# Attention values by column-strip matmuls, and DMA requests spread over the steps

**Profile.** How to read it: one execution, slowest core, us unless ns; L and a number is a source line. 1 busy time by engine, 2 the same in 40 slices (tenths; PEclk the granted TensorE clock), 3 DMA queues, 4 the chain that set the end, 5 groups by cost and what they waited for, 6 DMA issues and landing times.

```text
span 295.1 us, 6710 instructions
## 1 busy us (share of the span) xinstructions
PE 240.3 (81%) x2191; PEld 216.1 (73%) x2192; DVE 163.6 (55%) x616; ACT 127.7 (43%) x395; POOL 88.1 (30%) x101
## 2 busy tenths in 40 slices
PE   8897898686798799868615999999999999999300
PEld 8874587465796478646504999999999999999300
DVE  4298887976339868796784125252434343432244
ACT  1378578652256937864320242424232323333004
POOL 5000370035710037003472023232524242424413
PEclk9999999995599869997656799999999999999955
DMA  7999999999992000000322112313132323231363
GB/s 243 292 329 330 348 346 189 188 193 200 211 312 73 0 0 0 0 0 0 105 75 72 32 17 41 56 28 56 29 56 30 53 39 45 42 41 15 41 213 107
DMA packets 26492, 32.79 MB, mean 111 GB/s; under 512 B 2239, under 2 KB 22913, under 8 KB 26476
## 3 DMA queue, kind: packets, MB, share of 16 engines
q1 hardware_dynamic: 21190, 27.80, 36.0%
q0 software_dynamic: 4080, 3.97, 9.4%
q10 hardware_dynamic: 1206, 0.83, 0.9%
HBM read 18.95 MB, written 13.64 MB: 110 GB/s over the span
## 4 chain that ended last, share of the span: by engine, by line
PE 50%; DVE 25%; ACT 8%; issue 6%; DMA 6%; POOL 4%; SPq 1%; DVEq 0%; ACTq 0%; POOLq 0%
PE ps L985 21%; PE ps L993 15%; DVE sb_big L605 7%; PE ps L849 4%; DVE sb_big L597 4%; POOL rows_in L410 2%; DVE sb_mx L611 2%; DVE sb_sc L613 2%; DMA sb_xin<-patches 2%; PE ps L930 2%; PE ps L976 2%; PE ps L942 1%; ACT sb_lnT L502 1%; PE ps L854 1%; ACT sb_qk L468 1%
## 5 line engine op out<-in xcount | busy, mean ns | idle before, releaser
L985 PE MATMUL ps<-sb_qk,sb_big 96*128 96x128 f32 (+1 forms) x552 | 66.9, 278 | 0.0
L985 PEld LDWEIGHTS ps<-sb_qk,sb_big 96*128 96x128 f32 (+1 forms) x552 | 66.1, 195 | 0.0
L434 POOL DMA_INDIRECT acc<-sb_xin,sb_tok_g x23 | 38.0, 1654 | 82.2 <-DVE sb_xin L775 82.2
L529 ACT ACTIVATE sb_big<-ps 128x384 f32<-128x384 f32 x46 | 20.1, 488 | 74.5 <-PE ps L985 74.5
L993 PE MATMUL ps<-sb_w2s,sb_big 128*128 x276 | 48.5, 326 | 0.0
L993 PEld LDWEIGHTS ps<-sb_w2s,sb_big 128*128 128x128 f32 x276 | 44.3, 190 | 0.0
L384 POOL TENSOR_TENSOR sb_rstd<-sb_ve,sb_minus_half 128x2 f32<-128x2 f32 (+1 forms) x16 | 10.4, 649 | 90.9 <-DVE sb_ve L637 90.9
L770 DVE TENSOR_SCALAR sb_tok_g<-sb_qk,sb_cst 128x1 int32 x23 | 4.9, 214 | 52.1 <-PE ps L993 52.1
L597 DVE TENSOR_SCALAR sb_big<-sb_qk,sb_cst 96x256 f32<-96x256 f32 x64 | 18.2, 345 | 21.0 <-ACT sb_qk L468 20.9
L605 DVE COPY sb_big<-ps 32x48 f32<-32x48 f32 x128 | 26.6, 208 | 2.1
L481 ACT ACTIVATE sb_big<-ps 32x48 f32<-32x48 f32 x128 | 25.6, 200 | 1.7 <-PE ps L887 0.4
(11 more groups left out here) (137 smaller groups left out, 364.3 us busy)
## 6 DMA issues: line engine op xcount, KB each, us to landing
rows_in<-sb_empty SPq DMA_DIRECT2D x8, 832.0 KB, 10.3
sb_w1s<-w SPq DMA_DIRECT2D x8, 576.0 KB
sb_w2s<-w SPq DMA_DIRECT2D x8, 576.0 KB
sb_qk<-rows_in SPq DMA_DIRECT2D x23, 104.0 KB, 1.9
sb_xin<-patches SPq DMA_DIRECT2D x6, 384.0 KB, 6.6
acc<-sb_empty SPq DMA_DIRECT2D x1, 1152.0 KB, 8.8
sb_xin<-patches SPq DMA_DIRECT2D x4, 192.0 KB, 4.7
sb_b2s<-b SPq DMA_DIRECT2D x1, 768.0 KB
```

Source lines behind the costliest of these rows:

```text
L434: nc.gpsimd.indirect_dma_start(out=acc, out_offset=bass.IndirectOffsetOnAxis(ap=tok_g[:, b], axis=0), in_=yb[:, b], in_offset=None, comput ...
L529: ins = nc.scalar.activation(hid[:, b, u * 3:u * 3 + 3].rearrange("p m q -> p (m q)"), ps[:, 2 + 2 * b + u, 0:3 * P], ACT.Gelu)
L985: ins = mm(ps[:, 2 + 2 * b + m // 3, m % 3 * P:(m % 3 + 1) * P], w1c[0:K, b, c, m * P:(m + 1) * P], xgT[0:K, b, c], start=(c == 0), stop=( ...
```

**Starting point.**

| | before |
|---|---|
| time, median of 3 (lowest to highest) | 296.52 us (295.47 to 299.27) |
| the profiled execution: its time, its span | 297.01 us, 295.1 us |
| PE busy | 240.3 us (81%) |
| DVE busy | 163.6 us (55%) |
| ACT busy | 127.7 us (43%) |
| POOL busy | 88.1 us (30%) |
| mean granted PE clock | 0.898 |
| share of the chain of waits (whole span) on VectorE's value copies, L605 | 7% |
| HBM read, written | 18.95 MB, 13.64 MB |

**Task.**

```python
h = patches @ W_tok.T                                   # 1024 x 192
# layer 0: every head has its own 16 -> 48 projection
qkv = einsum('bnhd,hde->bnhe', h.reshape(b, n, 12, 16), W_qkv) + b_qkv
h = layernorm(h + softmax(q @ k.T / sqrt(192)) @ v @ W_out + b_out)
# layer 1: full 192 -> 576 projection
q, k, v = split(layernorm(h) @ qkv_w.T)
x = h + softmax(q @ k.T * 16**-0.5) @ v @ proj_w.T + proj_b
t = layernorm(x)
for e in range(8):                                      # top-2 gates cw
    out += cw[:, e:e+1] * (gelu(t @ w1[e].T + b1[e]) @ w2[e].T + b2[e])
h = layernorm(h + x + out)
```

**Change tried.** Values: the weight columns of one head group (3 heads of 16) are streamed against 32 tokens of the tile, and the result goes to partition strip h of the PSUM bank; for each quarter, chunk of features and head group there is one matmul. The bank then has the layout of `vbd`, and one copy of 32x192 moves one head group of all quarters: two copies on ScalarE and two on VectorE. Layer 0's value weights become one block-diagonal array over all 192 columns. SyncE requests the zeroing, the second group's inputs and the expert weights after named steps. The small array `wheads` now shares its memory with `xr`.

```diff
--- before.py
+++ after.py
@@ -37,7 +37,7 @@
 FC, NC_ = 96, 2
 HC = FC // HD
 ACT_HEADS = 2
-ACT_QUADS = 2
+ACT_GROUPS = 2
 VW = HD + 1
 QT = 32
 KC = 3
@@ -80,7 +80,7 @@
 
 
 
-C_ID, C_U, C_HM, C_IO, C_TOK, C_END = np.cumsum([0, P, P, HC, BLOCKS + 1, TG + XB + 1]).tolist()
+C_ID, C_U, C_HM, C_VM, C_IO, C_TOK, C_END = np.cumsum([0, P, P, HC, NC_ * H, BLOCKS + 1, TG + XB + 1]).tolist()
 
 
 def constants():
@@ -91,6 +91,9 @@
     c[:, C_U:C_U + P] = tok[:, None] < tok[None, :]
     for h in range(HC):
         c[h * HD:(h + 1) * HD, C_HM + h] = 1.0
+    for k in range(NC_):
+        for h in range(HC):
+            c[h * HD:(h + 1) * HD, C_VM + k * H + HC * k + h] = 1.0
     c[:, C_IO:C_TOK] = np.arange(BLOCKS + 1)
     c[:, C_TOK:C_TOK + TG] = tok[:, None] + P * np.arange(TG)
     c[:, C_TOK + TG:C_TOK + TG + XB] = 2 * T + tok[:, None] + P * np.arange(XB)
@@ -146,8 +149,8 @@
         mask_k = sb("mask_k", [FC, H * QT], BF16)
         minus_half = sb("minus_half", [P, 2])
         wtok = sb("wtok", [P, KIN, D])
-        wheads = sb("wheads", [FC, NC_, 3, HD])
-        wqkv1 = sb("wqkv1", [FC + 1, NC_, 3, FC])
+        wqk1 = sb("wqk1", [FC + 1, NC_, 2, FC])
+        wv1 = sb("wv1", [FC + 1, NC_, D])
         wqkv2 = sb("wqkv2", [FC, NC_, 3 * D])
         wout = [sb(f"wout{a}", [FC + 1, NC_, D]) for a in range(2)]
         wgate = sb("wgate", [FC + 1, NC_, E])
@@ -204,6 +207,7 @@
         hw = sb("hw", [P, TG, 2, E])
         toks = sb("toks", [P, TG])
         xr = sb("xr", [P, NT, D])
+        wheads = xr[0:FC, 0, 0:NC_ * 3 * HD].rearrange("p (c k e) -> p c k e", c=NC_, k=3)
         cnt = sb("cnt", [P, E])
         cmpb = sb("cmpb", [P, E, E])
         nblk = sb("nblk", [P, E])
@@ -266,11 +270,11 @@
             return ps[:, TG * second + t, :]
 
 
-        def v_part(t, q, h):
-            return bank(t, True)[QT * q:QT * q + QT, 0:D].rearrange("p (c n) -> p c n", c=KC)[:, :, HD * h:HD * h + HD]
-
-        def vbd_part(t, q, h):
-            return vbd[QT * h:QT * h + QT, t, q, :, VW * h:VW * h + HD]
+        def v_part(t, h):
+            return bank(t, True)[QT * h:QT * h + QT, 0:D].rearrange("p (q c n) -> p q c n", q=4, c=KC)
+
+        def vbd_part(t, h):
+            return vbd[QT * h:QT * h + QT, t, :, :, VW * h:VW * h + HD]
 
         def xr_before(t, g):
 
@@ -307,27 +311,42 @@
                 sp.dma_start(dst[FC:FC + 1, NC_ - 1, :], bias).then_inc(s_wlater, 16)
             sp.dma_start(wqkv2[:], w_qkv2).then_inc(s_wlater, 16)
 
-            sp.wait_ge(s_zero_tile, 1)
-            for e in range(E + 1):
+            def after(stage, t, g):
+                sp.wait_ge(S[{"tok": "tok", "s": "score", "proj": "proj"}[stage.rstrip("01")]], nth(stage, t, g))
+
+            def zero_rows(e):
                 last = min((e + 1) * CAP, E * CAP + P)
                 sp.dma_start(rows_in[e * CAP:last].rearrange("(r p) d -> p r d", p=P),
                              empty[:].unsqueeze(1).broadcast_to([P, (last - e * CAP) // P, RW])
                              ).then_inc(s_zeroed, 16)
-            sp.dma_start(acc[T:].rearrange("(r p) d -> p r d", p=P),
-                         empty[:, 0:D].unsqueeze(1).broadcast_to([P, NT + XB, D])).then_inc(s_acc, 16)
-            with sp.Fori(1, G) as g:
-                for t in range(TG):
-                    sp.wait_ge(S["tok"], nth("tok", t, g - 1))
-                    if t == 0:
-                        for u, half in enumerate(halves):
-                            sp.dma_start(xin[:, 0, half], x[g * TG][:, half]).then_inc((s_x[0], s_x_rest)[u], 16)
-                    else:
-                        load_x(t, g * TG + t)
-            sp.dma_start(b2s[:], b2.partition_broadcast(P)).then_inc(s_wmoe, 16)
-            for e in range(E):
+
+            def load_expert(e):
                 sp.dma_start(w1s[0:FC, e], w1[:, e]).then_inc(s_wmoe, 16)
                 sp.dma_start(w1s[FC:FC + 1, e, NC_ - 1, :], b1[e:e + 1]).then_inc(s_wmoe, 16)
                 sp.dma_start(w2s[:, e], w2[:, e]).then_inc(s_wmoe, 16)
+
+            sp.wait_ge(s_zero_tile, 1)
+            zero_rows(E)
+            zero_rows(0)
+            sp.wait_ge(S["tok"], nth("tok", 0, 0))
+            for u, half in enumerate(halves):
+                sp.dma_start(xin[:, 0, half], x[TG][:, half]).then_inc((s_x[0], s_x_rest)[u], 16)
+            zero_rows(1)
+            for t in range(1, TG):
+                after("tok", t, 0)
+                load_x(t, TG + t)
+            for e in range(2, E):
+                after(("s0", "proj0", "s1")[e // 2 - 1], 3 * (e % 2), 0)
+                zero_rows(e)
+            after("proj1", 0, 0)
+            sp.dma_start(acc[T:].rearrange("(r p) d -> p r d", p=P),
+                         empty[:, 0:D].unsqueeze(1).broadcast_to([P, NT + XB, D])).then_inc(s_acc, 16)
+            after("proj1", 3, 0)
+            sp.dma_start(b2s[:], b2.partition_broadcast(P)).then_inc(s_wmoe, 16)
+            load_expert(0)
+            for e in range(1, E):
+                after(("tok", "tok", "s0", "s0", "proj0", "proj0", "s1")[e - 1], 3 * ((e - 1) % 2), 1)
+                load_expert(e)
 
 
             sp.wait_ge(s_xr, TG + NT)
@@ -446,7 +465,8 @@
         def _(act):
             act.dma_start(msk[:], masks).then_inc(s_masks, 16)
             act.dma_start(wheads[:], w_qkv1).then_inc(s_wheads, 16)
-            act.dma_start(wqkv1[FC:FC + 1], b_qkv1).then_inc(s_wq1, 16)
+            act.dma_start(wqk1[FC:FC + 1], b_qkv1[:, :, 0:2]).then_inc(s_wq1, 16)
+            act.dma_start(wv1[FC:FC + 1, 0].rearrange("p (c n) -> p c n", c=NC_), b_qkv1[:, :, 2]).then_inc(s_wq1, 16)
 
             def take_h(t, g):
                 act.wait_ge(S["tok"], nth("tok", t, g))
@@ -476,9 +496,8 @@
 
                 act.wait_ge(s_vbd, HK)
                 act.wait_ge(S["v_mm"], nth(f"v{a}", t, g))
-                for q in range(ACT_QUADS):
-                    for h in range(HK):
-                        ins = nc.scalar.activation(vbd_part(t, q, h), v_part(t, q, h), ACT.Copy)
+                for h in range(ACT_GROUPS):
+                    ins = nc.scalar.activation(vbd_part(t, h), v_part(t, h), ACT.Copy)
                 ins.then_inc(S["v_act"], 1)
 
             def exponentials(a, t, g):
@@ -586,9 +605,14 @@
 
 
             dve.wait_ge(s_wheads, 16)
-            nc.vector.tensor_tensor(wqkv1[0:FC].rearrange("p c k (h e) -> p (c k) h e", h=HC),
-                                    wheads[:].rearrange("p c k e -> p (c k) e").unsqueeze(2).broadcast_to([FC, NC_ * 3, HC, HD]),
-                                    hmask[0:FC].unsqueeze(1).unsqueeze(3).broadcast_to([FC, NC_ * 3, HC, HD]),
+            for c in range(NC_):
+                nc.vector.tensor_tensor(wqk1[0:FC, c].rearrange("p k (h e) -> p k h e", h=HC),
+                                        wheads[:, c, 0:2].unsqueeze(2).broadcast_to([FC, 2, HC, HD]),
+                                        hmask[0:FC].unsqueeze(1).unsqueeze(3).broadcast_to([FC, 2, HC, HD]),
+                                        ALU.mult).then_inc(s_wq1, 1)
+            nc.vector.tensor_tensor(wv1[0:FC].rearrange("p c (h e) -> p c h e", h=H),
+                                    wheads[:, :, 2].unsqueeze(2).broadcast_to([FC, NC_, H, HD]),
+                                    cst[0:FC, C_VM:C_IO].rearrange("p (c h) -> p c h", c=NC_).unsqueeze(3).broadcast_to([FC, NC_, H, HD]),
                                     ALU.mult).then_inc(s_wq1, 1)
 
             def keys(a, t, g, s):
@@ -600,9 +624,8 @@
 
             def values(a, t, g, s):
                 dve.wait_ge(S["v_mm"], nth(f"v{a}", t, g))
-                for q in range(ACT_QUADS, 4):
-                    for h in range(HK):
-                        ins = nc.vector.tensor_copy(vbd_part(t, q, h), v_part(t, q, h))
+                for h in range(ACT_GROUPS, HK):
+                    ins = nc.vector.tensor_copy(vbd_part(t, h), v_part(t, h))
                 ins.then_inc(S["v_dve"], 1)
 
             def maxima(a, t, g, s):
@@ -865,7 +888,7 @@
             def keys_queries(a, t, g):
 
                 if a == 0:
-                    pe.wait_ge(s_wq1, 16 + 1)
+                    pe.wait_ge(s_wq1, 2 * 16 + NC_ + 1)
                     pe.wait_ge(S["lnT"], nth("turn", t, g))
                 else:
                     pe.wait_ge(S["ln_ev"], nth("ln0", t, g))
@@ -873,7 +896,7 @@
                     for c in range(NC_):
                         dst = bank(t, second)[0:FC, c * P:(c + 1) * P]
                         if a == 0:
-                            ins = mm(dst, wqkv1[:, c, kind], lnT[:, c, t], start=True, stop=True)
+                            ins = mm(dst, wqk1[:, c, kind], lnT[:, c, t], start=True, stop=True)
                         else:
                             for k in range(NC_):
                                 ins = mm(dst, wqkv2[:, k, kind * D + c * FC:kind * D + (c + 1) * FC], lnT[0:FC, k, t],
@@ -882,12 +905,18 @@
 
             def values(a, t, g):
                 pe.wait_ge(S["q_ev"], nth(f"qk{a}", t, g))
```

(18 more changed lines are left out.)

**Predicted.** VectorE was taken to hold back the attention stage most, with TensorE nearly as full. From 296.5 us, less 12 for copies, plus 8 for matmuls, it forecast about 292.5 us, between 284 and 304 us.

**After the run.** Change in run time: +0.75%.

The changed kernel takes 298.18 us (median of 20 runs, 295.34 to 300.28) where the kernel before takes 296.58 us in the same comparison (median of 20, 294.29 to 299.99). The ratio is 1.0075, 95% interval 1.005 to 1.010: slower, by under 1%. Some executions of every kernel run in a slower state with a lower granted clock: the medians are of all executions, the ratios of the others alone. The profiled execution took 299.5 us and has a span of 297.5 us.

The account below looks back on a forecast made before the run.

Parts of the forecast that it names:

- Smaller copies: Attention stage, sixteen value steps: two 32x192 VectorE copies replace eight of 32x48, saving 15 us of VectorE, 12 us on the chain.
- New matmuls: Attention stage, TensorE: value steps grow from 4 to 64 instructions, 27 us more work, 8 us of it reaching the chain.
- Spread requests: Pacing zeroing and expert weights moves transfers that nothing on the chain awaits before 156 us: worth 0 to 1 us.
- The case against: Attention stage: 27 us of matmuls exceed TensorE's 16.6 us idle, ending near 306 us; slower by over 2% had 0.22.

**Why the prediction was wrong.**

The main cause: the longer TensorE code arrives late. The change adds 960 matmul passes to the run (3,151 against 2,191), the instruction queue fetches 22 packets instead of 8, and TensorE stands still for 2.0, 3.5 and 2.6 us in the changed kernel; each time it starts again 1.3 to 1.6 us after an instruction packet has ended. Two kinds of wait are shown. With TensorE's loop over the two groups written out, so that it never branches back, the 3.5 us gap vanished and the kernel took 293.9 us, ratio 0.993. With the old request order put back, so that zeroing and expert weights hold the DMA engines busy up to 90 us, the gaps inside the first group grew to 3.2, 1.9 and 4.3 us and the kernel took 306.3 us, ratio 1.040; in its second group, with the engines quiet, none over 0.2 us was left although ten instruction packets were fetched there.

The Trainium skill, page "Runtime: NRT & Kernel Launch", section "Instruction fetch mechanics", says that each sequencer fetches its code in blocks of 16 KiB over its own DMA queue, and that a taken branch to a block that is not held forces a stall. This trace agrees: 0.36 MB in 22 packets is 16 KB each, and the branch back cost 3.5 us. The section also calls the crossing of a block mostly hidden. Here that held for most crossings. It failed by more than 1 us eight times in four kernels, always with the long code and with the DMA engines at a share of 0.87 or more when the packet is listed; the short code of the kernel before had five packets fetched under such traffic and no gap over 0.3 us.

Point by point. "The gapless kernel" is the changed kernel with the loop written out and the other transfers moved away from the gaps; its longest gap is 0.3 us. It took 302.1 us as a whole, because it asked for the expert weights too late, but its attention stage can be read.

- **Smaller copies, 12 us off the chain: near, net of the matmuls.** With the expected size of one copy at 358 ns, it measured 360 ns. In the gapless kernel the last matmul of the attention stage ended at 136.5 us instead of 149.6 us. 0.6 us of that is an earlier start, which leaves 12.5 us, with the new matmuls included, where the prediction had 12 less 8. Not all of it is the copies: the old kernel ran its second group at a lower mean granted clock (0.85 against 0.91). Compared at nearly equal clock, a group is 4.3 us (the first) and 5.9 us (the second, against the old values with spread requests) shorter, 10 us in all. How much the copies alone give, without the matmuls, was not measured.
- **New matmuls, 8 us on the chain out of 27 us of work: mis-sized by far.** A step was put at 2.4 us, from one attend step of 24 passes in 0.91 us, 0.038 us per pass. It takes 0.90 us, so 0.2 us more than before, or 3 us in all 16 steps. The row was misread: it stands at a granted clock of 0.50. At 1.00 the same step takes 0.56 us, 0.023 us per pass, which gives 1.5 us for 64. Scaled by the columns as well, 48 against 68, it gives 1.05 us as an estimate, which is near the 0.90 measured. The rest was not tried apart.
- **Term left out: the code itself.** The prediction counted matmuls as time on the array and not as instructions to be fetched. The gaps over 0.3 us sum to 9 us (2.0, 0.5, 3.5, 2.6, 0.4). The two long ones inside a group are followed by stretches at a lower granted clock (0.80, 0.50 and 0.84 from 24 to 36 us; 0.54 and 0.60 from 108 to 116 us), where the gapless kernel is granted 1.00. With the loop written out, group 1 is 4.4 us shorter for 2.5 us less of gaps, so the clock costs nearly as much again as the gap. From the first group's start to the last matmul the changed kernel takes 14.4 us more than the gapless one: 9 us of gaps, and 5 us that were not measured apart and that the clock can account for.
- **Spread requests, 0 to 1 us: right alone, wrong in this pair.** On the old values they changed nothing (ratio 0.9989, 0.9959 to 1.002). On the new ones they save 8 us (306.3 to 298.2 us; 3% by the ratios 1.040 and 1.0075), because they leave room for the fetches. The prediction asked only whether something waits for the data that is moved.
- **The case against, TensorE sets the stage and the time is 306 us: the engine was right and the mechanism wrong.** It set 27 us of new matmuls against 16.6 us of TensorE's idle time. The matmuls added 3 us, and the idle time was more, since the stretch from 50 to 95 us was left out, which has 8 us of it. TensorE's share of the chain rose from 50% to 70%, and it is 69% without gaps too, where VectorE's is 8% instead of 25%: the share rose as the copies left the chain. The time lost went to late code and the lower clock.

The sum of 292.5 us went wrong in the size of the matmul term, 8 us where the stage as a whole gained 10 to 12.5 us with the matmuls in it, and in a term that it did not have, 14 us of late code and lower clock. The 12.5 us less and the 14.4 us more are both read against the same gapless kernel. Their difference, 1.9 us, is only how much longer the stage took in the changed kernel than in the old one. That it is near the 1.6 us between the medians shows that the loss lies in the attention stage, and does not test the split.

That half of the change is better than all of it fits this reading: with strips in layer 1 alone the kernel took 293.0 us, ratio 0.989 (0.9825 to 0.9951). The gap at the branch back stayed there (3.43 us), the ones inside the groups shrank to 0.7 us or less.

Not settled: why the gap at 24 us was gone when the loop was written out, although the transfers at that time were requested as before (a packet is listed at 21.5 us there, and at 23.15 us in the changed kernel); when a packet is asked for, which the profile doesn't say; and how long a loop can be before it is fetched again. The kernel with all gaps gone and the weights asked for in time was not built.

**What to carry to other kernels.**

When a change replaces a few large instructions by many small ones, count the instructions too, and compare the packets of the instruction queue before and after. Where an engine stands still with "issue" as its releaser, in the middle of a run of equal instructions, look for an instruction packet in or just before the gap; if one is there each time, the engine waits for code: keep heavy transfers away from there, and write out a short loop if its body no longer stays held. Look at the granted clock behind each such gap, since it can cost nearly as much again. Look at it, too, for every row that a price is taken from: one read at the lower clock made the matmuls here look 1.6 times as dear.

**What the runs showed of the hardware that was not expected.**

- Strip matmuls over four column strips of the array ran at 0.83 us for 64 passes on the chain, 13 ns each, or 26 ns for one f32 matmul of 48 columns, which the trace shows as two passes. The attend step's matmuls of 68 columns, also in strips 32 wide, took 0.56 us for 24 passes at a granted clock of 1.00, 23 ns each, and 0.91 us at 0.50.
- A loop that was run twice was fetched once in the kernel before (no instruction packet on q8 from 82 to 148 us), and twice in the changed one (nine packets in that stretch). The loop with half of the added passes was fetched again too, with seven.
- With the DMA engines at their limit (share 1.00 to 1.03 from 61 to 65 us) the long code left a gap of 4.3 us, though the instruction packets take 0.5% of the engines' time. One packet took 2.8 us under load, where those in quiet stretches take 0.9 to 1.6 us.
- From the end of an instruction packet to the next matmul it took 1.3 to 1.6 us in fourteen gaps of five kernels, and a gap for a branch back to code not held was 3.4 to 3.9 us long.
- A copy from PSUM of 32x48 on VectorE takes 208 ns and one of 32x192 takes 360 ns: four times the elements for 1.7 times the time.
